# A graph layer's node stage: upper halves of s_a and v_a copied by ScalarE instead of loaded, and the load of X issued last in SyncE's round

## The diff under test

Three edits, all in `nodes`:

- `load_h` loads v_a into partitions 0 to 63 only (two transfers instead of four) and s_a into partitions 0 to 63 only (one instead of two); H_LOADS counts four transfers instead of seven.
- ACT gets a new step `double`, in five pieces (COPIES): piece 0 waits for `h_in` and copies v_a's lower 64 partitions to the upper 64 (64 x 3000), pieces 1 to 4 do the same for two of s_a's eight rows each (64 x 1000). For tile t+1 they stand in ACT's order behind chunks 21, 22, 23, 27 and 29 of tile t (`DOUBLE`); for tile 0 ahead of the first fills. Each counts on a new semaphore, and DVE's chunk 0 and POOL's g0 wait for all five of it instead of for `h_in`. PE's own wait for `h_in` stays.
- In SP's round `load_x(t + 1)` moves from behind `store_sums` to the end, behind `load_rotated`.

```diff
-    H_LOADS = 16 * (2 + 4 + 1)
+    H_LOADS = 16 * (1 + 2 + 1)
+    h_ready = sem("h_doubled")
+    COPIES = 5
...
+    DOUBLE = [21, 22, 23, 27, 29]
     HIGH, TAKE_SUMS, TAKE_PARTS = 5, 12, 20
...
         def load_h(t, u):
             if not (isinstance(t, int) and t < 2):
                 sp.wait_ge(u1_out, t - 1)
-            for b in range(4):
+            for b in range(2):
                 sp.dma_start(v_a[u][V * b:V * b + V, :, :, :].rearrange("p j c n -> p (j c n)"),
                              hv_rows[t]).then_inc(h_in[u], 16)
             sp.dma_start(h_parts[u][:, :].bitcast(F32), hp[t]).then_inc(h_in[u], 16)
-            for b in range(2):
-                sp.dma_start(s_a[u][S * b:S * b + S, :, :].rearrange("p j n -> p (j n)"),
-                             hs_rows[t]).then_inc(h_in[u], 16)
+            sp.dma_start(s_a[u][0:S, :, :].rearrange("p j n -> p (j n)"), hs_rows[t]).then_inc(h_in[u], 16)
...
                 store_sums(t + 1, 1 - u)
-                load_x(t + 1, 1 - u)
                 if not (isinstance(t, int) and t + 2 >= NT):
                     load_sums(t + 2)
                 load_rotated(t + 1, 1 - u)
+                load_x(t + 1, 1 - u)
...
             if g == 0:
-                pool.wait_ge(h_in[u], (t - u) * (H_LOADS // 2) + H_LOADS)
+                pool.wait_ge(h_ready, (t + 1) * COPIES)
...
+        def double(t, u, i):
+
+            if i == 0:
+                act.wait_ge(h_in[u], (t - u) * (H_LOADS // 2) + H_LOADS)
+                to, frm = v_a[u][S:128, :, :, :], v_a[u][0:S, :, :, :]
+                to, frm = (a.rearrange("p j c n -> p (j c n)") for a in (to, frm))
+            else:
+                to, frm = s_a[u][S:128, 2 * i - 2:2 * i, :], s_a[u][0:S, 2 * i - 2:2 * i, :]
+            nc.scalar.activation(to, frm, ACT.Copy).then_inc(h_ready, 1)
...
+        for i in range(COPIES):
+            double(0, 0, i)
...
+                    if n in DOUBLE:
+                        double(t + 1, 1 - u, DOUBLE.index(n))
...
             if n == 0:
                 dve.wait_ge(v_in[u], (t - u) * 32 + 64)
-                dve.wait_ge(h_in[u], (t - u) * (H_LOADS // 2) + H_LOADS)
+                dve.wait_ge(h_ready, (t + 1) * COPIES)
```

## The program it belongs to

```python
u0 = einsum('nu,nv,uvw->nw',  xs, a0, Wu_ss) * INV64 + einsum('nui,nvi,uvw->nw',  xv, a1, Wu_vv) * (INV_SQRT3 * INV32)
u1 = einsum('nu,nvi,uvw->nwi', xs, a1, Wu_sv) * INV_SQRT2048 + einsum('nui,nv,uvw->nwi', xv, a0, Wu_vs) * INV_SQRT2048
u0 = u0 + xs @ Lu_s * INV8
u1 = u1 + einsum('nui,uw->nwi', xv, Lu_v) * INV_SQRT32
return x + h + concatenate([u0, u1.reshape(n, 96)])
```

## Baseline

| | us |
|---|---|
| median of 3 runs | 6877.38 |
| lowest and highest of them | 6873.49, 6881.0 |
| the profiled execution, its own time | 6827.63 |
| its span, first to last instruction | 6825.8 |

### One profiled run, no edit

The page is one execution under the profiler, slowest core; times in us unless marked ns, Lnnn a source line. Parts: engine busy times, 40 slices in busy tenths (PEclk is TensorE's granted clock), DMA queues, the critical chain, the costliest instruction groups (busy, mean ns, idle before and its releaser), DMA issues.

```text
span 6825.8 us, 128952 instructions
## 1 busy us (share of the span) xinstructions
PE 6036.7 (88%) x40400; PEld 3095.0 (45%) x40400; DVE 5883.5 (86%) x9732; ACT 2139.9 (31%) x4505; POOL 5792.6 (85%) x2829
## 2 busy tenths in 40 slices
PE   3988888888599999999999999998999989999998
PEld 3888888888333333333333333333333333333333
DVE  4777777777499999999999999999999989999898
ACT  3555555555222222222222222222222222222222
POOL 4788777777598888898988989888898889889898
PEclk7999999999799999999999999999999999999999
DMA  7555555555688888888888888888888888888886
GB/s 264 111 113 110 111 110 110 111 109 109 125 195 188 194 192 188 195 187 195 188 195 192 187 195 188 194 190 191 193 186 195 186 192 195 189 195 187 194 190 142
DMA packets 569691, 1174.20 MB, mean 172 GB/s; under 512 B 241853, under 2 KB 430893, under 8 KB 540605
## 3 DMA queue, kind: packets, MB, share of 16 engines
q1 hardware_dynamic: 367532, 1075.03, 70.4%
q0 software_dynamic: 202000, 97.69, 8.5%
HBM read 950.98 MB, written 220.12 MB: 172 GB/s over the span
## 4 chain that ended last, share of the span: by engine, by line
DMA 37%; POOL 11%; SPq 8%; issue 8%; PE 5%; ACT 2%; DVE 1%; ACTq 0%; POOLq 0%; DVEq 0%
DMA v_more<-sum_vectors 15%; DMA sum_vectors<-st 15%; POOL G L976 7%; DMA s_b<-sum_scalars 5%; POOL VP L983 3%; SPq L915 3%; DMA v_b<-sum_vectors 2%; SPq L894 2%; PE U L1199 2%; SPq L902 1%; PE U L1183 1%; PE ring L1156 1%; ACT ring L1040 1%; SPq L923 1%; SPq L892 1%
## 5 line engine op out<-in xcount | busy, mean ns | idle before, releaser
L976 POOL TENSOR_TENSOR G<-s_a,s_b 128x1000 f32<-128x1000 f32 x1100 | 2543.6, 2338 | 526.2 <-DMA s_b<-sum_scalars 305.5
L1183 PE MATMUL U<-P,sum_w 128*32 128x500 f32 x9600 | 1605.1, 588 | 167.6 <-DVE P L1101 167.4
L1101 DVE TENSOR_TENSOR VP<-ring,v_a 128x1000 f32<-128x1000 f32 x1200 | 1363.8, 1192 | 428.3 <-ACT ring L1040 404.8
L1101 DVE TENSOR_TENSOR P<-ring,v_b 128x1500 f32<-128x1500 f32 x800 | 1368.6, 1711 | 35.5 <-PE U L1183 20.7
L1101 DVE TENSOR_TENSOR P<-ring,v_a 128x1500 f32<-128x1500 f32 x800 | 1367.8, 1710 | 0.0
L1221 PE MATMUL U<-VP,w_vv 128*32 128x500 f32 x2400 | 1214.6, 589 | 0.0
L1199 PE MATMUL U<-G,w_ss 128*32 128x500 f32 x8800 | 1208.5, 593 | 1.7 <-POOL G L976 1.4
L1040 ACT ACTIVATE ring<-v_more 128x500 f32<-128x500 f32 x900 | 516.3, 588 | 1890.5 <-DMA v_more<-sum_vectors 1025.3
L391 POOL DMA_INDIRECT agg<-total,to_i x400 | 817.4, 2044 | 263.7 <-DMA agg<-total,to_i 131.0
L986 POOL TENSOR_TENSOR VP<-VP 128x1000 f32<-128x1000 f32 x400 | 934.2, 2335 | 31.4
L983 POOL TENSOR_TENSOR VP<-VP 128x1000 f32<-128x1000 f32 x400 | 938.4, 2346 | 0.0
(11 more groups left out here) (93 smaller groups left out, 6970.4 us busy)
## 6 DMA issues: line engine op xcount, KB each, us to landing
v_more<-sum_vectors SPq DMA_DIRECT2D x400, 562.5 KB, 12.9
s_a<-h_scalars SPq DMA_DIRECT2D x200, 1000.0 KB, 23.7
v_a<-h_vectors SPq DMA_DIRECT2D x400, 375.0 KB, 12.4
s_b<-sum_scalars SPq DMA_DIRECT2D x800, 125.0 KB, 11.2
v_b<-sum_vectors SPq DMA_DIRECT2D x400, 187.5 KB, 6.1
sum_vectors<-st SPq DMA_DIRECT2D x600, 62.5 KB, 11.2
agg<-zeros POOLq DMA_DIRECT2D x25, 1262.5 KB, 40.5
xn<-x SPq DMA_DIRECT2D x100, 312.5 KB
```

Of the source, the lines that this page charges most:

```text
L976: nc.gpsimd.tensor_tensor(G[(u * NG + g) % 2][:, :, :], s_a[u][:, j0:j0 + JG, :], s_b[:, k, :].unsqueeze(1).broadcast_to((128, JG, T)), AL ...
L1101: nc.vector.tensor_tensor(out, ring[n % NR][:, 0:T].unsqueeze(1).broadcast_to((128, out.shape[1], T)), b, ALU.mult).then_inc(made, 1)
L1183: return nc.tensor.matmul(to, w, moving, start=start, stop=(at == stops[g] and end))
```

## On the chip

The edit saved 3.9% of the run time.

| | before | after |
|---|---|---|
| median of 4 runs, us | 6875.43 (6868.24 to 6881.0) | 6608.76 (6601.53 to 6610.45) |
| profiled execution, us | 6827.63 | 6607.67 |
| its span, us | 6825.8 | 6605.9 |

The ratio is 0.9611, 95% interval [0.9600, 0.9623]: 267 us less. The forecast was 6653, the range 6600 to 6765.

The account below looks back on a forecast made before the run. The prediction took a PE, DVE, POOL and ACT ring, lengthened by late loads, as the node-stage bound. Tiles from 49.82 to 47.65 us gain 215, plus 9 at the start: 6877.4 - 224 = 6653 us, range 6600 to 6765.

Parts of the forecast that it names:

- the three arcs: Node-stage tile: U0 to g4 16.16, g4 to POOL's last addition 30.25, back to U0 1.16; 47.57 us.
- one good tile: Node-stage tile before the change whose v_b and v_more came in time; took 47.57 us, against 49.82 average.
- Three transfers less: DMA queue, node stage: removing two v_a and one s_a transfer takes 9.3 us of queue from each tile.
- rival 1: Slower: ACT stalls at the first copy for late s_a; tile 50.55 us, +72, about 6950 us; chance 0.05.
- X at the end: SP's queue: X and A no longer run ahead, 3.2 us more for v_b and v_more; alone doesn't release v_b.
- The copies: ACT, node stage: five copies take 7.1 us a tile, hidden in ACT's idle wait for DVE, costing nothing.
- The new wait: ACT's first copy waits for h_in; s_a lands 22.8 us into the tile, 5.3 us before it costs anything.
- The start: Before the first tile: stores of st no longer queue as long behind tile 0's operands, saving 9 us once.
- I keep the distance: Final step: run median assumed to stay 49.8 us above the profiled execution, turning 6604 into 6653 us.
- Rival 2: Half the gain: node-stage tiles still differ in which load is late; period 48.7 us, total 6757 us; chance 0.10.
- rival 3: Further gain: DVE bounds the node stage; tile 45.75 us, total 6465 us; chance 0.05.
- rival 4: No change: the stores of st are themselves slow, v_b late as before; 6877 us; chance 0.04.

Follow-up runs that it names:

- experiment 9: Changed kernel with PE's use of g2 behind chunk 7 instead of chunk 9; 6539.86 us, ratio 0.951.
- 10: Changed kernel with use of g2 behind chunk 7 and use of g5 behind chunk 16 instead of 17; 6536.87 us, ratio 0.9507.
- 11: Changed kernel with three group places moved up (9 to 7, 17 to 16, 25 to 24) and POOL's last sum behind chunk 30; 6427.13 us, ratio 0.9358.
- 12: As 11, with POOL's first sum behind chunk 6 instead of 7; 6404.63 us, ratio 0.9325.
- 4: Kernel before with one of v_a's four transfers replaced by an ACT copy of 32 partitions; 6689.97 us, ratio 0.9734.
- experiment 5: Kernel before with two of v_a's four transfers replaced by an ACT copy of 64 partitions, s_a and X as before; 6615.15 us, ratio 0.9617.
- experiment 6: Kernel before, no copies, s_a by one transfer over 128 partitions, h_scalars' rows stored twice in DRAM; 6626.36 us, ratio 0.9635.
- experiment 2: Kernel before with only the load of X moved to the end of the round; 6734.27 us, ratio 0.9787.
- experiment 3: Changed kernel with X loaded where it was before, so only halved loads and copies; 6620.36 us, ratio 0.962.
- experiment 1: Kernel before, unchanged, profiled a second time; 6879.82 us, ratio 1.0002.
- experiment 7: Changed kernel with four extra ACT copies of 64 x 1000 ahead of the fill of chunk 24; 6597.64 us, ratio 0.9665.
- experiment 8: Changed kernel with nine extra ACT copies of 64 x 1000 ahead of the fill of chunk 24; 7150.33 us, ratio 1.0474.

## Afterwards

### Why the prediction held, and where it was off

**The bound.** Right. The period of 47.59 us is the sum of the three arcs, on average over the tiles from 3000 to 6500 us 16.16 + 30.26 + 1.17, that one good tile had shown; 47.65 was forecast. That this tile could stand for all was partly luck: it was one of four so short among 99. That this ring and not DVE limits it was shown by moving its parts (experiments 9 to 12): the period falls as the places move, down to DVE's work, with the DMA share rising to 0.76.

**Three transfers less.** The mechanism was right. Experiments 4 and 5 show the size of it: the lateness was about 2.65 us a tile at the median, so the first 3.9 us of queue paid and the other 5.4 did not. That a pair of transfers over 64 partitions does not run side by side, on which the case against rival 1 rested, is borne out by the pair of experiment 5, whose halves land 4.7 us apart, and by the single transfer of experiment 6, which takes 4.7 us for both. The Trainium skill, "SBUF — State Buffer", section "Can I just issue two DMAs to hit both halves?", says that only one transfer over all 128 partitions reaches all the ports. The ports themselves are in no trace; the times agree, 4.7 us against 9.4 for the same bytes.

**X at the end.** By itself right: the wait for the stores of st takes its place, and v_b and v_more gain 3 us where 3.2 was worked out (experiment 2). I had not said what that would be worth alone: over half of the gain (1.47 of 2.65 us a tile), though beside the halved loads it is worth nothing (experiment 3). The two parts remove the same lateness, so their gains don't add.

**The copies.** Hidden, as summed, and a little cheaper: 2.71 + 4 x 0.98 = 6.6 us a tile by the times between starts, not 7.1. The first starts 23.55 us into the tile (23.5 was said).

**The new wait.** ACT has no wait for h_in in the stretch: in the tile shown s_a lands 10.7 us after its issue at 4791.21, 13.5 us into the tile. I had put it at 22.8, having taken off only the two v_a transfers. The queue ahead of the operands is shorter too: the first v_a transfer, issued 1.3 us into the tile in both kernels, lands 4.5 us after its issue where it had taken 10.9. That step erred on the careful side and changed nothing.

**The start.** 7.7 us rather than 9: from the issue of A to DVE's first product 36.9 us before, 29.2 after.

**The sum and its anchor.** From one profiled execution to the other it is 220.0 us: 221.0 in the node stage (4932.0 - 4711.0; forecast 215), 7.7 at the start (9), less 8.6 by which the node stage began later in the second (A is issued at 1806.33 against 1797.74, behind an edge stage that the change doesn't touch). The sum was 224. The step that was off is the last one, "I keep the distance": the median of before lay 49.8 us above the profiled execution, the median of after 1.1. It is 48.7 us too much, the sum 4 too much in the other direction: together the 45 us between 6653 and 6609. The distance was for the most part more lateness of loads (experiment 1: 50.23 us a tile and 49.82 in the execution that I read), and the change removes the loads' lateness whole, whatever its size; the rest, 17 of 57 us, lay ahead of the node stage. On the chip where before takes 6828, the ratio with four extra free copies (experiment 7) is 0.9665, elsewhere those of the changed kernel and of experiments 3 and 5 are 0.961 to 0.962: there the gain is smaller because the kernel before is faster. Three sums in the prediction are a little off and change nothing: by its own formula the tiles of 47.2 and 48.2 us give 6609 and 6708, not 6605 and 6705, and the copies at the dearer price 8.2 us, not 8.3.

**Rival 1.** Its condition, s_a as late as 32.1 us into the tile, did not occur. The stall that it feared, put at the same place with extra copies, costs more than it said. It took a stall at chunk 24 to fill DVE's slack first; experiment 8 shows that it is added to the ring: 47.59 + 4.44 is 52.0 of the 53.06; the other 1.0 us I put down to the slower PE of the section at the end, which no run separates. By that, a stall of 2.23 us (49.82 - 47.59) would have been enough to undo the gain, not 4.07; no run tried one of that size. Rival 2 fell by the even periods, rival 3 by DVE's wait at chunk 3, which stayed at 1.44 us, rival 4 by the landing of the stores of st, 10.6 to 1.7 us.

### What to carry over

Where loads are late in a queue, look for the ring that bounds the tile when they come in time, and count the gain down to it and no further; two edits that each shorten the same lateness don't add up. If a median lies above the profiled execution, ask what the difference consists of before keeping it: where it is the very lateness that the change removes, it goes too. When the ring bounds, move all of its places together, since one moved alone gains only a part and shifts the rest of the wait to the next (0.73 us a tile in experiment 9, nothing more in 10, 1.83 in 11).

### What the runs showed of the hardware

**One wide transfer against two narrow.** 2000 KB into 128 partitions took 4.7 us of the queue, as long as 1000 KB into 64 (experiments 5 and 6). Undoing the pair gave the whole gain of the change without a copy on ACT.

**ACT's copies within SBUF.** By form:

```profile
L1029 ACT ACTIVATE s_a<-s_a x296: 1012/1019/1027, 3006.4 to 6489.3; 64x1000 f32<-64x1000 f32 x148
L1029 ACT ACTIVATE v_a<-v_a x74: 2706/2710/2714, 3003.7 to 6477.5; 64x3000 f32<-64x3000 f32 x74
```

From 1000 to 3000 elements a copy grows by 1691 ns, 0.85 ns an element with 174 ns fixed. By that line I estimate 597 ns for 500 elements to SBUF, and to PSUM they take 592 in this kernel (on 128 partitions, not 64): no difference between the two shows here at this size. The Trainium skill, "ScalarE: Activation LUTs", section "Step-by-step: what each stage is for", has PSUM as the faster destination. The rows of this case don't bear that out.

**PE at a lower clock after a stall.** In experiment 8, PE stood 3.65 us for DVE in the tile shown. Stretches around it (the columns as in the earlier trace rows):

```profile
4735.00:4739.10 4.10, 0.49 (x2) 0.00 (x0) 1.21 (x2) 4.04 (x7) 3.92 (x2) 1.00 0.00 0
4739.10:4740.00 0.90, 0.86 (x8) 0.16 (x8) 0.90 (x1) 0.88 (x2) 0.00 (x0) 0.82 0.63 165
4740.00:4742.00 2.00, 2.00 (x8) 1.17 (x4) 2.00 (x3) 1.28 (x2) 0.00 (x0) 0.50 0.81 212
4742.00:4744.00 2.00, 2.00 (x11) 0.48 (x10) 2.00 (x3) 0.00 (x0) 0.09 (x1) 0.73 0.93 249
4744.00:4750.00 6.00, 6.00 (x50) 1.80 (x49) 5.59 (x5) 1.78 (x3) 5.92 (x3) 1.00 1.04 214
```

The granted clock was full during the wait, fell to 0.50 (1.2 of 2.4 GHz) once PE worked again and was back at 1.00 behind 4744; eight matmuls took 1.42 us there (1.04 in the changed kernel). Over the stretch from 2720 to 6500 us it was 0.95, where the changed kernel has 1.00.
